# A two-layer graph kernel: index requests on two queues, small vectors asked for later, and a one-step scaling of the last two tiles

### Which function is being tuned?

```python
# x (1250, 512) f32; src, dst (21250,) int32, sorted by dst (every node also has a loop)
agg = segment_sum(x[src], dst)                       # first layer
h = (1.0 + eps) * x + agg
h = relu(batch_norm(h @ W1 + b1, g1, be1))           # 512 -> 1024, over the nodes
h = relu(batch_norm(h @ W2 + b2, g2, be2))           # 1024 -> 512
x = layernorm(x + (x + h))
h = relu(x @ lW1 + lb1) @ lW2 + lb2                  # second layer, 512 -> 256 -> 512
out = layernorm(x + h + segment_sum(h[dst], src))
```

### What does the change do?

SyncE's queue no longer asks for src between dst and x; ScalarE's queue asks for src, as its first request. The request for eps, which was the first on ScalarE's queue, goes behind the store of the pairs. The six requests for vectors move from ScalarE's queue to SyncE's, behind all loads of x and the two second-layer vectors, into a buffer that lies elsewhere. The transpose of the vectors on TensorE moves from ahead of the first transposes of x to just ahead of the last part of the aggregation (its input at that time is long landed, and it uses PSUM bank 0 in place of 2), and VectorE's copy of it moves to behind the one-hots. In the last layer norm, tiles 8 and 9 are scaled as (x - mean) * (1/std), where the mean is worked out in a step of its own that doesn't wait for the standard deviation; the other eight keep x * (1/std) + shift, with the shift worked out after 1/std.

```diff
@@ buffers
-        par_r = tmp("par_r", [P, P], F32)
...
         u32 = misc("u32", [P, UR // 2, L], F32)
+        par_r = u32[:, UR // 2 - 1, 0:P]
@@ SyncE's queue
             sp.dma_start(dst_i[0:ER, :], dst.rearrange("(p f) -> p f", p=ER)).then_inc(dst_in, 16)
-            sp.dma_start(src_i[0:ER, :], src.rearrange("(p f) -> p f", p=ER)).then_inc(src_in, 16)
+
             sp.dma_start(xs[:, 0:half, :], x[0:half * P, :].rearrange("(t p) d -> p t d", p=P)).then_inc(x_in, 16)
             sp.wait_ge(runs_asked, 1)
...
             sp.dma_start(b2_all[:, :], lb2.rearrange("(o d) -> o d", o=1).broadcast_to([P, D])).then_inc(b2_in, 16)
+            for r, (v, t) in enumerate(((b1, HT), (g1, HT), (be1, HT), (b2, DT), (g2, DT), (be2, DT))):
+                r0 = r * HT if r < 3 else 3 * HT + (r - 3) * DT
+                sp.dma_start(par_r[r0:r0 + t, :], v.rearrange("(t p) -> t p", p=P)).then_inc(par_in, 16)
@@ ScalarE's queue
-            act.dma_start(eps_in[:, :], eps.rearrange("(o d) -> o d", o=1).broadcast_to([P, 1])).then_inc(eps_in_s, 16)
-            for r, (v, t) in enumerate(((b1, HT), (g1, HT), (be1, HT), (b2, DT), (g2, DT), (be2, DT))):
-                r0 = r * HT if r < 3 else 3 * HT + (r - 3) * DT
-                act.dma_start(par_r[r0:r0 + t, :], v.rearrange("(t p) -> t p", p=P)).then_inc(par_in, 16)
+            act.dma_start(src_i[0:ER, :], src.rearrange("(p f) -> p f", p=ER)).then_inc(src_in, 16)
             act.wait_ge(pair_set, 1)
             act.dma_start(pairs.rearrange("(p f) -> p f", p=ER), pair[0:ER, :]).then_inc(pair_out, 16)
+            act.dma_start(eps_in[:, :], eps.rearrange("(o d) -> o d", o=1).broadcast_to([P, 1])).then_inc(eps_in_s, 16)
@@ VectorE, start
-
+            v.wait_ge(pair_out, 16)
             v.wait_ge(eps_in_s, 16)
-            v.wait_ge(par_T, 1)
-            v.wait_ge(pair_out, 16)
             link(nc.vector.tensor_scalar(eps1[:, :], eps_in[:, :], 1.0, None, ALU.add))
-            nc.vector.tensor_copy(par[:, :], ps[:, 2, 0:3 * BT]).then_inc(par_set, 1)
@@ VectorE, behind the one-hots
+            v.wait_ge(par_T, 1)
+            nc.vector.tensor_copy(par[:, :], ps[:, 0, 0:3 * BT]).then_inc(par_set, 1)
             v.wait_ge(par_set, 1)
@@ VectorE, last layer norm
+            def ln2_mean(k):
+                r = rows[k]
+                v.wait_ge(ln2_sum_set, k + 1)
+                nc.vector.tensor_scalar(ln_r[0:r, k, 1:2], ln_m[0:r, k:k + 1], 1.0 / D, None,
+                                        ALU.mult).then_inc(ln2_mean_set, 1)
+
             def ln2_scale(k):
                 r = rows[k]
                 v.wait_ge(ln2_std, k + 1)
+                if k in dve_tiles:
+                    nc.vector.reciprocal(ln_r[0:r, k, 0:1], ln_std[0:r, k:k + 1]).then_inc(ln2_aff, 1)
+                    return
                 link(nc.vector.reciprocal(ln_r[0:r, k, 0:1], ln_std[0:r, k:k + 1]))
...
             def ln2_apply(k):
                 r = rows[k]
+                v.wait_ge(ln2_mean_set, dve_tiles.index(k) + 1)
                 v.wait_ge(ln2_aff, k + 1)
-                nc.vector.tensor_scalar(x1[0:r, k, :], x1[0:r, k, :], ln_r[0:r, k, 0:1], ln_r[0:r, k, 1:2],
-                                        ALU.mult, ALU.add).then_inc(out_dve, 1)
+                nc.vector.tensor_scalar(x1[0:r, k, :], x1[0:r, k, :], ln_r[0:r, k, 1:2], ln_r[0:r, k, 0:1],
+                                        ALU.subtract, ALU.mult).then_inc(out_dve, 1)
...
+                if s - 1 in dve_tiles:
+                    ln2_mean(s - 1)
@@ TensorE
             pe.wait_ge(ident_set, 1)
-            pe.wait_ge(par_in, 6 * 16)
-            nc.tensor.transpose(ps[:, 2, 0:3 * BT], par_r[0:3 * BT, :], ident[0:3 * BT, 0:3 * BT]).then_inc(par_T, 1)
             for k in range(half):
                 x_cols(k)
...
                 pe.wait_ge(n_out_set, 2)
-                pe.wait_ge(par_set, 1)
...
+            pe.wait_ge(AT_set, NG)
+            pe.wait_ge(par_in, 6 * 16)
+            nc.tensor.transpose(ps[:, 0, 0:3 * BT], par_r[0:3 * BT, :], ident[0:3 * BT, 0:3 * BT]).then_inc(par_T, 1)
             for u in tail_units:
                 aggregate(*u)
```

More of the change, by code:

```diff
@@ L262, in gnn_kernel @@
         v_sum, vh_set, vl_set, base_set = sem("v_sum"), sem("vh_set"), sem("vl_set"), sem("base_set")
+        ln2_mean_set = sem("ln2_mean_set")
         y_sum, ln2_sum_set, ln2_var, ln2_std, ln2_aff, out_pool, out_dve = (
```

### What did one profiled run look like?

The page is one execution under the profiler, slowest core; times in us unless marked ns, Lnnn a source line. Parts: engine busy times, 40 slices in busy tenths (PEclk is TensorE's granted clock), DMA queues, the critical chain, the costliest instruction groups (busy, mean ns, idle before and its releaser), DMA issues.

```text
span 247.6 us, 3897 instructions
## 1 busy us (share of the span) xinstructions
PE 232.3 (94%) x1454; PEld 198.7 (80%) x1454; DVE 156.2 (63%) x362; ACT 134.1 (54%) x233; POOL 87.5 (35%) x83
## 2 busy tenths in 40 slices
PE   0869999999999999999999999999999999999990
PEld 0847988778888888888888888888889997888970
DVE  1679999883966344555544326164886899796374
ACT  0756864664767067444455504457471639926373
POOL 5510000004910006565654500423456459701251
PEclk9997999999999999999999999999999999999999
DMA  4477700000066501111000087503209920000334
GB/s 102 157 220 221 188 0 3 1 3 3 3 265 257 177 1 45 42 42 45 0 0 0 4 197 153 106 3 65 42 6 169 201 84 3 0 0 0 131 127 161
DMA packets 32323, 19.96 MB, mean 81 GB/s; under 512 B 21927, under 2 KB 27084, under 8 KB 32302
## 3 DMA queue, kind: packets, MB, share of 16 engines
q1 hardware_dynamic: 31796, 19.45, 29.2%
q0 software_dynamic: 160, 0.13, 0.2%
q10 hardware_dynamic: 346, 0.10, 0.2%
HBM read 8.51 MB, written 5.92 MB: 58 GB/s over the span
## 4 chain that ended last, share of the span: by engine, by line
PE 72%; DVE 10%; DMA 7%; ACT 6%; issue 2%; SPq 1%; POOL 1%; DVEq 0%
PE ps L1282 22%; PE ps L1221 17%; PE ps L1299 11%; PE ps L1345 9%; PE ps L1363 6%; PE ps L1312 3%; DMA plane_T<-planes 2%; PE ps L1201 2%; DMA src_i<-in_src 2%; DVE xT L985 2%; DMA pairs<-pair 2%; DVE hot_s L850 2%; ACT planes L715 1%; DVE small_t L943 1%; DMA run<-pairs,start_i 1%
## 5 line engine op out<-in xcount | busy, mean ns | idle before, releaser
L943 DVE BATCH_NORM_STATS2 small_t<-ps 128x6 f32<-128x500 f32 (+1 forms) x36 | 21.6, 599 | 38.7 <-PE ps L1282 25.2
L1221 PE MATMUL ps<-AT,xh 128*128 128x500 f32 (+2 forms) x120 | 42.6, 366 | 0.3 <-ACT AT L569 0.3
L1221 PE MATMUL ps<-AT,xl 128*128 128x500 f32 (+2 forms) x120 | 40.9, 352 | 0.0
L1282 PE MATMUL ps<-h0h,wh 128*128 128x500 f32 (+1 forms) x96 | 33.9, 353 | 0.0
L1282 PE MATMUL ps<-h0h,wl 128*128 128x500 f32 (+1 forms) x96 | 33.9, 353 | 0.0
L1282 PE MATMUL ps<-h0l,wh 128*128 128x500 f32 (+1 forms) x96 | 33.8, 352 | 0.0
L485 POOL TENSOR_TENSOR wl<-w2s,wh 128x512 fp32r<-128x512 f32 x8 | 11.1, 1382 | 43.9 <-ACT wh L689 43.9
L480 POOL TENSOR_TENSOR wl<-w1s,wh 128x512 fp32r<-128x512 f32 x8 | 10.1, 1303 | 45.7 <-ACT AT L569 45.7
L1221 PEld LDWEIGHTS ps<-AT,xh 128*128 128x128 f32 (+1 forms) x120 | 22.6, 188 | 3.2 <-ACT AT L569 0.5
L1221 PEld LDWEIGHTS ps<-AT,xl 128*128 128x128 f32 (+1 forms) x120 | 22.7, 189 | 2.7
L1299 PE MATMUL ps<-a1h,wh 128*128 128x500 f32 (+1 forms) x96 | 23.7, 355 | 0.0
(11 more groups left out here) (148 smaller groups left out, 511.2 us busy)
## 6 DMA issues: line engine op xcount, KB each, us to landing
turns<-half_out SPq DMA_DIRECT2D x10, 320.0 KB, 2.2
out<-x SPq DMA_DIRECT2D x9, 256.0 KB
w1s<-in_L_gnn_W SPq DMA_DIRECT2D x4, 512.0 KB, 7.3
w2s<-in_L_gnn_W SPq DMA_DIRECT2D x8, 256.0 KB, 2.8
xs<-in_x SPq DMA_DIRECT2D x1, 1280.0 KB, 7.8
xs<-in_x SPq DMA_DIRECT2D x1, 1024.0 KB
lws<-in_L_gnn_W SPq DMA_DIRECT2D x1, 512.0 KB, 4.4
lw2s<-in_L_gnn_W SPq DMA_DIRECT2D x1, 512.0 KB, 4.3
```

The source lines that it names most:

```text
L943: link(nc.vector.bn_stats(stats[:, 6 * c:6 * c + 6], ps[:, zbank(t, c), 0:c1 - c0]))
L1221: last = mm(o, part[0:r, k, d * P:d * P + P], AT[0:r, k, c0:c1], start=(k == 0 and j == 0), stop=(k == NT - 1 and j == 1))
L1282: last = mm(ps[:, zbank(t, c), 0:c1 - c0], w[:, t, d * P:d * P + P], h[c][:, d, :], start=(d == 0 and j == 0), stop=(d == DT - 1 and j == 2))
```

### How long did it take before?

| what | value |
|---|---|
| time, median of 3 runs | 249.69 us (249.58 to 250.25) |
| profiled execution, its own time | 249.47 us |
| span in the profile | 247.6 us |
| TensorE busy | 232.3 us (94%) |
| VectorE busy | 156.2 us (63%) |
| ScalarE busy | 134.1 us (54%) |
| GpSimd busy | 87.5 us (35%) |
| chain that ended last: TensorE, VectorE, DMA | 72%, 10%, 7% |

### What happened to the run time?

Run time stayed within half a per cent, down by 0.2%.

The changed kernel takes 249.27 us (median of 20 runs, 248.99 to 249.83) where the kernel before took 249.75 us (20 runs, 249.43 to 250.25) beside it: a ratio of 0.998, with a 95% interval of 0.9974 to 0.9986. That is 0.48 us, or 0.19%, faster. The span of the profiled execution fell from 247.6 to 247.1 us.

A forecast was written before the change was run, and what follows sets the result against it. The prediction took all three changed places to lie on the chain that sets the end: -0.35 + 0.2 - 0.2, about -0.35 us, or 249.3 us, between 248.6 and 249.9 us.

The forecast's parts named there:

- The start: From src's load to the first one-hots: src asked for alongside dst, on its own queue, ends VectorE's wait; gain 0.35 us.
- The wait of 0.48 us for src: VectorE, finished with the destinations, stood idle 0.48 us until src landed, before packing pairs; this wait could go whole.
- the store and the gathers only move forward by that amount: Behind the packing of the pairs: their store and the gathers start earlier by the 0.35 us won, nothing more.
- The middle: Last part of the aggregation, TensorE without a gap: the vectors' transpose put ahead of it adds about 0.2 us, pipelined.
- The end: Last tile's layer norm: the 0.23 us shift between 1/std and scaling leaves the chain; gain counted as 0.2 us.
- The way to a slower end: At the start: eps taking 5.6 us would land at 11.5 us, delaying x's splitting; about 250.7 us, given little weight.
- the 0.15 us ahead of the second run: Splitting of x at the start: the only slack against late eps, which would land 1.2 us after splitting began before.

### Why was the prediction partly right?

The main cause of the measured 0.48 us is the move of the request for eps to behind the store of the pairs. With that move alone undone the kernel took 250.41 us, 0.55 us more than the kernel before on the same chip (ratio 1.0019), where the changed kernel has a ratio of 0.998: the move is worth about 0.4%, or 1.0 us, and with eps early the rest of the change costs about half a microsecond. The six vectors are not the cause: with them alone ahead of the store the kernel took 249.42 us in the same series. While the early request for eps was in flight, the DMA engines moved 107 to 185 GB/s from 4.5 to 6 us, in place of 274 to 401, so that the first half of x landed at 9.59 us in place of 8.39, and the store of the pairs, which shares the engines with x, at about 9.6 us in place of 8.9 at the latest. One thing stays open: the kernel before had eps ahead of everything on ScalarE's queue, where it landed in 3.5 us, and the run that undoes the move has it behind src, where it took 6.1 us. So the 1.0 us is the price of that place. That eps and the vectors held back the kernel before as well is shown by the kernel with src back where it was: at the start it differs from the kernel before in these seven requests and the transpose of the vectors alone, and its first one-hot started at 15.77 us in place of 16.82.

- **The start, forecast as 0.35 us from src on a queue of its own.** This step failed, in size and in cause. Lead means the time by which the changed kernel reached a point ahead of the kernel before. The pairs were packed 0.40 us earlier, near the forecast, but the first one-hot came 1.12 us earlier, and neither comes from src's queue. With src alone put back on SyncE's queue the first one-hot started at 15.77 us (15.70 us in the changed kernel), VectorE didn't wait for src, and the time was 249.07 us; the pairs were even packed 0.53 us earlier than in the changed kernel, since dst was there by 3.54 us and not at 4.53. The wait of 0.48 us for src in the kernel before had been read as a late request; it went away with eps behind the store and src in its old place. And that the store and the gathers only move forward by that amount was wrong: with src on its own queue and all seven small requests ahead of the store, the pairs were packed 0.59 us earlier than in the kernel before and the gather still started 0.13 us later. How long the store takes went by what else was in flight: in the four traces in which the gather waited for it, it landed 0.04 to 0.61 us behind x, whether asked for at 5.04 or at 5.97 us. The Trainium skill, page "DMA: Bandwidth & Descriptors", section "Rules for kernel authors", says that spreading requests over several issuing engines doesn't raise bandwidth, since they all run on the same 16 DMA engines, and only saves time of the issuing sequencer; the two starts of 15.77 and 15.70 us agree.
- **The middle, forecast as 0.2 us of cost for the transpose ahead of the last part of the aggregation, in which TensorE has no gap.** Right in mechanism, mis-sized: the lead fell by about 0.35 us there, and in the kernel without the transpose it stayed (0.83 us at 57.50 us, 0.82 us at 77.62 us).
- **The end, forecast as 0.2 us from a last scaling that no longer waits for the shift.** Right: the scaling starts 0.27 us after 1/std does, in place of 0.45 us, which is 0.18 us.
- **The way to a slower end, that eps would land late behind the store.** It didn't come about: asked for at 5.88 us, eps took 2.9 us, not 5.6, and was there at about the time at which VectorE had its start rows (8.81 us). With src back on SyncE's queue VectorE did wait 0.70 us for eps, but the splitting of x still began at 9.16 us, and at 10.26 us in the kernel before. The slack was larger than the 0.15 us ahead of the second run, too: in the kernel before VectorE also stood idle for 0.38 us ahead of the first run.
- **Left out of the sum: two losses.** At the first batch norm 0.19 us went, where VectorE stood still for 0.23 us and TensorE then waited 0.16 us for ScalarE. And of the lead of 1.12 us at the first one-hot, 0.28 us was gone when TensorE had built the early groups of one-hots into AT. The granted clock was at half (1.2 of 2.4 GHz) for about 3.4 us in both traces (means of 0.84 and 0.82 from 15 to 20 and from 20 to 25 us before, 0.94 and 0.72 after; each mean below 1 stands for twice what it lacks to 1, as a share of 5 us), but it lay later against the work in the changed kernel: the four filler matmuls ahead of the fifth group took 1.03 us in place of 0.60. As far as the traces show, this loss belongs to that execution and not to the change: from the first one-hot to the second pair of groups it took 8.26 us (7.98 us before), but the kernel with src back on SyncE's queue took 7.99 us and the one without the transpose 8.03 us, both with the same fillers at 0.60 us. Taking the four fillers out left the time at 249.34 us.

The total was near the forecast by luck, because these errors offset each other. In the two profiled executions: 1.12 at the start, less 0.28, less 0.34 (the transpose, by the lead), less 0.19, less 0.04 in the rest, plus 0.18 at the end, is 0.45 us, beside 0.48 us by the medians and 0.35 us in the forecast.

### What carries over to other kernels?

A request is not priced by its bytes: 0.5 KB of eps, asked for early, cost 1.0 us here. Ask for what isn't needed at the start behind the loads that set it, the scalar broadcast to all partitions first of all, and look at the GB/s of the first stretches to see whether the DMA engines are waiting. When a DMA looks late, look at what else is in flight before giving it a queue of its own. Work moved out of an idle stretch into a stage in which TensorE has no gap can cost more than its own duration there: the transpose, 0.25 us long, cost 0.35 us.

### What did the runs show of the hardware that was not expected?

One request of 0.5 KB, four bytes to each of 128 partitions from one address, slowed a load of x (1,280 KB by the profile) that was asked for at nearly the same time by 1.2 us (8.39 to 9.59 us), with the DMA engines 0.41 to 0.59 busy meanwhile. Six requests for 36 rows of 512 bytes didn't (8.17 us). The Trainium skill, page "DMA: Bandwidth & Descriptors", section "Specifications", puts the smallest transfer that runs at line rate at 512 bytes, below which a read-modify-write is done. The two kinds of request (pieces of 4 and of 512 bytes) fall on the two sides of that figure, as it would have it; whether the size of the pieces, their common address or something else is the reason, no run here tells.

VectorE's stop of 0.22 to 0.23 us between 1/std and the product with the gains shows in the changed kernel and in all six experiments, and not in the kernel before (0.04 us). It comes at the first of twelve tiles alone; the profile names nothing behind it but VectorE's own instruction ahead of it, and its cause stays open.
